# A graph network layer on one core: new engine orders in steps 0 to 4 and in the last steps, and other banks for the final differences

## The chip, the cores and the metric

The kernel runs on one core of a Trainium2 chip. Five engines of the core work side by side, each through its own list of instructions: PE (matrix products), DVE (vector work), ACT (activations, copies, scaling by a column), POOL (a second, slower vector engine) and SP (it issues the DMAs here). The engines are tied together by semaphores alone. The metric is the time of one execution in microseconds (us); less is better.

## The reference

64 graphs of N = 128 nodes, H = 256 features each. `adj` holds integers; the entries 1 to 4 are D = 4 edge labels.

```python
mask = (adj[None] == labels[:, None, None, None])
weight = mask / (sum(mask, axis=-1, keepdims=True) + EPS)
agg = einsum('dbmn,bnh->bmdh', weight, hid)      # 4 labels, 4*256 features
out = relu(agg @ Wd.T + bd)
r = sigmoid(out @ Wri.T + bri + hid @ Wrh.T + brh)
z = sigmoid(out @ Wzi.T + bzi + hid @ Wzh.T + bzh)
n = tanh(out @ Wni.T + bni + r * (hid @ Wnh.T + bnh))
y = (1 - z) * n + z * hid
result = (y - mean(y)) / sqrt(var(y) + LN_EPS) * gamma + beta
```

Inputs and result are float32, the result 64 x 128 x 256.

## The kernel before

The graphs are taken two at a time: 32 pairs. Every fp32 operand is split into a rounded part and a rest (`x_hi`, `x_lo` and so on), and a product is three passes of matmuls, high times high, high times low and low times high. ACT makes the high parts (`y_high`, `x_high`), DVE or POOL the low ones (`y_low`, `split_x`, `round_sums` and `split_o_sums` for the hidden rows).

For a pair, PE first computes `y = x @ Wd` (512 columns at a time, into `y_bank`), then sums `y` over the neighbours with the label masks (`p_products`, `p_part`, into `p_bank`), while ACT scales the sum by the ratio of the label counts (`scale`) so that the next part can be added on top. `counted` is the small product that counts neighbours per row; DVE turns the counts into `rcount` and `ratio`. DVE then adds up the labels into `out_rows` (`labels_first`, `labels_second`), PE turns these rows round into `t_bank`, and ACT takes the relu. Then come the gates: sums of products of x and of the hidden rows with the weight blocks (`product`), collected in the banks `alpha`, `beta`, `gamma`, evicted by ACT to `c_sb`; sigmoid, tanh, the mixing (`mixing` on POOL, `mixed` on DVE), and the layer norm (`norm_stats`, `norm_sums` or `centre`, then `root` on POOL, then `normalise`).

The two graphs of a pair are the two halves of a 2 x 2 block product. Pair 0 takes it plainly; later pairs take seven products of sums of blocks in place of eight (blocks A11 to S4 of the left side, B11 to T4 of the right). From step 4 on, `y` is made in this way too (`fast_step`, counter n from 1, where n is the step less 3). T1 to T4 are sums of weight blocks that POOL and ACT and DVE make during steps 0 to 4.

The work is staggered: in step i the sums of pair i are made, the gates of pair i - 2, the mixing of pair i - 3 and the norm of pair i - 4. `head` does pairs 0 and 1 (steps 0 and 1), steps 2 to 5 are written out, a loop of 6 rounds holds steps 6 to 29, steps 30 and 31 are written out, and `tail` does what remains: the gates of pairs 30 and 31, the last of them plainly in banks of its own (the functions whose names begin with `end_`).

No scheduler is at work. For each engine there is one function for a step (`head`, `step`, `fast_step`, `tail` occur once per engine) and the order of the lines in it is the order of the instructions. An engine that waits for a semaphore holds up all that stands behind it in its list. The same `fast_step` serves step 4 (n = 1) and all later ones, with `if n == 1` where they differ.

In the final pair the gate results lie in `alpha` (tanh, `end_n`) and the difference x - n (`end_d`) in `gamma`. One of the hidden products of the same pair (`end_nh`) is also copied to `gamma`, by ACT, and so DVE waits for that copy (`end_nh_ready`) before the first of the final differences.

## Time and profile before

| | us |
|---|---|
| time, median of 3 runs | 508.15 |
| lowest and highest | 507.35, 508.65 |
| span of the profiled execution | 506.2 |

The profiled execution shows a span of 506.2 us from its first to its last instruction; its own time is not listed apart. The median lies 1.95 us above this span, which is what lies around it (the launch and the end) as far as the two can be set beside each other. PE is busy for 489.2 us of the span, DVE for 429.2, ACT for 421.7 and POOL for 369.9. A busy PE is PE with a matmul in flight; matmuls overlap, so that one with 512 columns lasts 0.39 us and the next starts 0.23 us after it.

### The profile page before, as it was taken

The numbers are of one execution on the slowest core, as the hardware profiler recorded it, in microseconds if no ns is written. First come the engines' busy times: TensorE is split into PE (matmuls) and PEld (weight loads), VectorE is DVE, ScalarE is ACT, GpSimd is POOL, SyncE is SP. The second block draws the span as 40 slices with busy tenths as digits, with TensorE's granted clock in tenths as the row PEclk, the third lists the DMA queues.
The fourth block names the chain that finished last, engine by engine and source line by source line (L and its number), as shares of the span: only waits on it lengthen the run. The fifth ranks groups of instructions, "written<-read, shape, count | busy, mean of one in ns | idle before, by whom it ended". The sixth has DMA issues, their size and how long they took to land.

```text
span 506.2 us, 10651 instructions
## 1 busy us (share of the span) xinstructions
PE 489.2 (97%) x2951; PEld 444.8 (88%) x2951; DVE 429.2 (85%) x1077; ACT 421.7 (83%) x819; POOL 369.9 (73%) x369
## 2 busy tenths in 40 slices
PE   7999889999999999999999999999999999999992
PEld 3789779999999999999999999999999999999891
DVE  4899998888888898888889888888988888888867
ACT  5878788898888888888888988888888888887872
POOL 2889887777778777778877777877777787775535
PEclk9999999999999999999999999999999999999997
DMA  8310222221122221112221111222211122110111
GB/s 283 121 54 1 84 84 74 73 57 50 52 66 73 73 73 52 52 41 73 73 73 72 53 51 42 73 73 73 68 50 40 60 73 73 52 41 23 43 43 62
DMA packets 20261, 33.42 MB, mean 66 GB/s; under 512 B 2256, under 2 KB 6992, under 8 KB 20240
## 3 DMA queue, kind: packets, MB, share of 16 engines
q1 hardware_dynamic: 19872, 32.38, 19.9%
q10 hardware_dynamic: 288, 0.52, 0.3%
q8 instruction: 9, 0.15, 0.2%
q0 software_dynamic: 80, 0.26, 0.1%
q14 instruction: 12, 0.10, 0.1%
HBM read 24.77 MB, written 8.39 MB: 66 GB/s over the span
## 4 chain that ended last, share of the span: by engine, by line
PE 86%; POOL 5%; DVE 5%; issue 2%; DMA 1%; ACT 0%; SPq 0%; POOLq 0%; ACTq 0%; DVEq 0%
PE y_bank L412 25%; PE alpha L412 24%; PE gamma L412 12%; PE p_bank L449 11%; PE beta L412 10%; PE t_bank L457 3%; DMA adj_in<-in_adjT 1%; PE t_bank L438 1%; POOL x_lo L1787 1%; POOL wo_lo L1744 1%; DVE y_lo L1208 1%; POOL x_rows L1748 1%; DVE wd_lo L1214 0%; DVE mix L1415 0%; DVE masks L1183 0%
## 5 line engine op out<-in xcount | busy, mean ns | idle before, releaser
L449 PE MATMUL p_bank<-y_hi,masks 128*128 128x256 f32 x256 | 67.0, 284 | 1.1 <-DVE y_lo L1208 0.4
L449 PE MATMUL p_bank<-y_lo,masks 128*128 128x256 f32 x256 | 66.5, 282 | 0.0
L1853 POOL TENSOR_TENSOR x_lo<-x_f,x_hi 128x1024 fp32r<-128x1024 f32 x27 | 65.0, 2409 | 1.5 <-ACT x_hi L991 1.5
L1856 POOL TENSOR_TENSOR y_lo<-shared,y_hi 128x512 fp32r<-128x512 f32 x28 | 36.5, 1303 | 24.6 <-ACT y_hi L1041 24.6
L1842 POOL TENSOR_TENSOR var_eps<-mean_var,ln_eps 128x2 f32<-128x2 f32 x27 | 5.2, 194 | 65.5 <-DVE mean_var L1460 65.5
L449 PEld LDWEIGHTS p_bank<-y_hi,masks 128*128 128x128 f32 x256 | 48.1, 188 | 4.5 <-issue 1.6
L449 PEld LDWEIGHTS p_bank<-y_lo,masks 128*128 128x128 f32 x256 | 48.2, 188 | 1.3
L412 PE MATMUL y_bank<-wd_hi,x_hi 128*128 128x512 f32 x112 | 46.7, 417 | 1.4 <-DVE shared L1489 1.4
L983 ACT ACTIVATE p_bank<-p_bank,ratio 128x256 f32<-128x256 f32 x112 | 45.2, 447 | 0.0
L412 PE MATMUL y_bank<-wd_lo,x_hi 128*128 128x512 f32 x112 | 44.3, 396 | 0.0
L412 PE MATMUL y_bank<-wd_hi,x_lo 128*128 128x512 f32 x112 | 44.1, 394 | 0.0
L412 PE MATMUL alpha<-wx_hi,x_hi 128*128 128x384 f32 x122 | 41.2, 337 | 1.4 <-ACT alpha L973 1.4
L412 PE MATMUL alpha<-wx_hi,x_lo 128*128 128x384 f32 x122 | 41.2, 338 | 0.0
L412 PE MATMUL alpha<-wo_hi,o_lo 128*128 128x384 f32 x122 | 41.2, 338 | 0.0
L412 PE MATMUL alpha<-wo_hi,o_hi 128*128 128x384 f32 x122 | 41.2, 338 | 0.0
L412 PE MATMUL alpha<-wx_lo,x_hi 128*128 128x384 f32 x122 | 41.0, 336 | 0.0
L412 PE MATMUL alpha<-wo_lo,o_hi 128*128 128x384 f32 x122 | 41.0, 336 | 0.0
L1864 POOL TENSOR_TENSOR shared<-x_rows,shared 128x512 f32<-128x512 f32 x28 | 36.2, 1293 | 2.9 <-ACT shared L1050 2.9
L1431 DVE SCALAR_TENSOR_TENSOR out_rows<-p_bank,rcount,bd_rows 128x256 f32<-128x256 f32 x56 | 27.1, 483 | 13.0 <-PE p_bank L449 10.4
L1868 POOL TENSOR_TENSOR shared<-shared 128x512 f32<-128x512 f32 x28 | 36.2, 1294 | 2.2
L1871 POOL TENSOR_TENSOR y_lo<-shared,y_hi 128x512 fp32r<-128x512 f32 x28 | 36.5, 1304 | 0.0
L1848 POOL TENSOR_TENSOR o_lo<-o_sums,o_hi 128x512 fp32r<-128x512 f32 x27 | 35.0, 1295 | 0.0
(315 smaller groups left out, 1791.6 us busy)
## 6 DMA issues: line engine op xcount, KB each, us to landing
x_f<-in_xT SPq DMA_DIRECT2D x32, 256.0 KB, 2.6
x_rows<-in_x SPq DMA_DIRECT2D x32, 256.0 KB, 2.6
out<-shared SPq DMA_DIRECT2D x31, 256.0 KB, 2.0
adj_in<-in_adjT SPq DMA_DIRECT2D x32, 128.0 KB, 2.1
shared<-in_wgT SPq DMA_DIRECT2D x2, 576.0 KB, 6.3
shared<-in_wdT ACTq DMA_DIRECT2D x2, 256.0 KB, 5.5
vec_rows<-in_vectors SPq DMA_DIRECT2D x1, 512.0 KB, 6.6
shared<-in_wgT SPq DMA_DIRECT2D x2, 192.0 KB, 7.1
```

Source lines behind the costliest of these rows:

```text
L412: done = nc.tensor.matmul(dst, m, w, start=(first and t == 0), stop=(last and t == 2), skip_group_check=inside)
L449: last = nc.tensor.matmul(p_bank[:, b * H:(b + 1) * H], masks[:, k % 2, g, d, :], part[:, g, d * H:(d + 1) * H], start=first, stop=(part i ...
L457: last = nc.tensor.transpose(t_bank[:, (2 * g + c) * N:(2 * g + c + 1) * N], out_rows[:, g, c * N:(c + 1) * N], ident[:, :])
L983: nc.scalar.activation(p_bank[:, b * H:(b + 1) * H], p_bank[:, b * H:(b + 1) * H], ACT.Copy, scale=ratio[:, k % 2, g, b:b + 1]).then_inc(p ...
L1431: nc.vector.scalar_tensor_tensor(out_rows[:, g, :], p_bank[:, 0:H], rcount[:, k % 2, g, 1:2], bd_rows[:, :], ALU.mult, ALU.add).then_inc(h ...
L1842: nc.gpsimd.tensor_tensor(var_eps[:, :], mean_var[:, :, 1], ln_eps[:, :], ALU.add).then_inc(ve_ready, 1)
L1848: nc.gpsimd.tensor_tensor(*split_lo(o_lo[:, i % 2, 3:7, :], o_sums[:, 1:5, :], o_hi[:, i % 2, 3:7, :]))\
L1853: nc.gpsimd.tensor_tensor(*split_lo(x_lo[:, k % XRING, :, :], x_f[:, k % 2, :, :], x_hi[:, k % XRING, :, :])).then_inc(xlo_ready, 1)
L1856: nc.gpsimd.tensor_tensor(*split_lo(y_lo[:, EVEN, half(1)], u3_y[:, :], y_hi[:, EVEN, half(1)]))\
L1864: nc.gpsimd.tensor_tensor(from_n[:, :], x_rows[:, m % 2, :, :].rearrange("p g f -> p (g f)"), n_sb[:, :], ALU.subtract).then_inc(from_read ...
L1868: nc.gpsimd.tensor_tensor(z_part[:, :].rearrange("p (g f) -> p g f", g=2), rz_sb[:, :, 1, :], from_n[:, :].rearrange("p (g f) -> p g f", g ...
L1871: nc.gpsimd.tensor_tensor(*split_lo(y_lo[:, ODD, half(1)], u2_y[:, :], y_hi[:, ODD, half(1)]))\
```

## The change

The number and kinds of the arithmetic instructions stay as they are. What changes is their order on PE, ACT, DVE and POOL in steps 0 to 4 and from step 30 on, some waits with it, and the place of `end_d`: it moves from `gamma` to the unused halves of `y_bank[0]` (graph EVEN) and `t_bank` (graph ODD). With that, the wait for `end_nh_ready` moves from the first final difference to the instruction that reads `end_nh`. In steps 5 to 29 the order is unchanged. The core of the diff:

```diff
-        end_n, end_d, end_mix = sides(alpha[:, :]), sides(gamma[:, :]), (y_bank[0][:, 0:H], t_bank[:, 0:H])
+        end_n, end_mix = sides(alpha[:, :]), (y_bank[0][:, 0:H], t_bank[:, 0:H])
+        end_d = (y_bank[0][:, H:2 * H], t_bank[:, H:2 * H])
...
-                    if b == 0:
-                        pe.wait_ge(masks_ready, D)
-                        counted(0)
+                pe.wait_ge(masks_ready, D)
+                counted(0)
...
+                pe.wait_ge(counts_ready, 1)
+                pe.wait_ge(masks_ready, 2 * D)
+                counted(1)
                 pe.wait_ge(ylo_ready[1], 2)
                 pe.wait_ge(out_ready, 1)
                 p_products(0, 1, False)
                 y_parts(1, 1, 0, 1)
                 scaled_part(0, 1)
-                pe.wait_ge(counts_ready, 1)
-                pe.wait_ge(masks_ready, 2 * D)
-                counted(1)
...
-                p_part(i, 1, False)
...
                 y_product(y_alpha, A11, B11, True).then_inc(yp1_done, 1)
                 if n == 1:
+
+                    pe.wait_ge(ylo_ready[1], 2 * YS)
+                    pe.wait_ge(out_ready, 2 * YS - 1)
+                    p_products(YS - 1, 1, False)
...
                 evict(ODD, 0, beta, c11_ready)
-                round_sums()
                 act.wait_ge(p4_done, 2)
                 evict(EVEN, 0, alpha, c21_ready)
                 act.wait_ge(c21_ready, 2)
                 nc.scalar.activation(alpha[:, :], vec_rows[:, 0:512], ACT.Copy).then_inc(alpha_loaded, 1)
+
+                act.wait_ge(wdt_sum, 4)
+                act.wait_ge(y_done[1], 2 * YS)
+                nc.scalar.activation(wd_block(T4)[0], wd_sum_of[T4], ACT.Copy).then_inc(wdt_hi_ready, 1)
+                round_sums()
...
+                if n == 1:
+
+                    z_gate()
+                    y11_high()
+                    u3_y_copy()
+                    gamma_seed()
+                    beta_seed()
+                    y22_high()
                     x_high()
...
+                    y21_high()
+                    r_gate()
+                    u2_copy()
+                    relu_blocks()
+                    scale(i, 0)
+                    y12_high()
+                    tanh()
...
+                tanh(last - 2)
                 act.wait_ge(t_done, PAIRS)
                 act.wait_ge(p3_done, last - 1)
                 nc.scalar.activation(o_hi[:, last % 2, 0:3, :], t_bank[:, N:4 * N].rearrange("p (b n) -> p b n", b=3),
...
                 nc.scalar.activation(o_hi[:, last % 2, 3, :], t_bank[:, 0:N], ACT.Relu).then_inc(ohi_ready, 1)
                 act.wait_ge(ohi_ready, PAIRS)
                 nc.scalar.activation(t_bank[:, :], t_bank[:, :], ACT.Relu).then_inc(relu_ready, 1)
-                tanh(last - 2)
...
+                evict(EVEN, alpha, p4_done, c21_ready)
                 act.wait_ge(c11_ready, last)
                 seed((EVEN, 1), half_bias[:, :])
-                evict(EVEN, alpha, p4_done, c21_ready)
-                for ready in (c11_ready, c21_ready, c22_ready, c12_ready):
-                    act.wait_ge(ready, last)
-                act.wait_ge(zpart_ready, last - 1)
+                act.wait_ge(c11_ready, last)
+                act.wait_ge(c21_ready, last)
                 act.wait_ge(rn_ready, last - 1)
                 nc.scalar.activation(rz_sb[:, :, 0, :], c_sb[:, :, 0, 128:GATE], ACT.Sigmoid).then_inc(late_r_ready, 1)
+                act.wait_ge(c22_ready, last)
+                act.wait_ge(c12_ready, last)
+                act.wait_ge(zpart_ready, last - 1)
                 nc.scalar.activation(rz_sb[:, :, 1, :], c_sb[:, :, 1, 128:GATE], ACT.Sigmoid).then_inc(rz_ready, 1)
                 act.wait_ge(xlo_ready, last - 1)
                 end_gate((ODD, 0), end_r_ready)
+                tanh(last - 1)
                 end_gate((ODD, 1), end_z_ready)
-                tanh(last - 1)
 
                 act.wait_ge(c21_ready, last)
                 end_tanh(ODD, 2)
+                scale_norm(last - 2)
                 act.wait_ge(x_gates_done, 1)
                 nc.scalar.activation(end_nh, beta[:, 0:128], ACT.Copy).then_inc(end_nh_ready, 1)
-                scale_norm(last - 2)
...
                 weights_d(0)
-                make_masks(0, 16)
+                masks_of_first(0)
+                masks_of_first(1)
                 weights_d(1)
+                masks_of_first(2)
+                masks_of_first(3)
                 weights_d(2)
                 weights_d(3)
                 y_low(0, 0, 0)
+                count_add(0)
                 invert(0)
                 y_low(0, 0, 1)
+                ratios(0)
...
-                y_low(1, 0)
                 dve.wait_ge(pre_ready, 1)
                 dve.wait_ge(p5_done, 2)
                 dve.wait_ge(u3_ready, 1)
                 nc.vector.tensor_tensor(c_sb[:, EVEN, 1, :], gamma[:, :], u3_sb[:, :], ALU.add).then_inc(c22_ready, 1)
-                sum_labels(3, 0)
+                y_low(1, 0)
+                labels_first(3, 0)
+                sum_s1()
+                labels_second(3, 0)
+                sum_s3_s2()
                 y_low(1, 1)
-                relu_sums()
+                sum_s4_low()
+                dve.wait_ge(p3_done, 2)
+                dve.wait_ge(u2_ready, 1)
+                dve.wait_ge(rz_ready, 1)
+                nc.vector.tensor_tensor(c_sb[:, ODD, 1, :], gamma[:, :], u2_sb[:, :], ALU.add).then_inc(c12_ready, 1)
...
+                if n == 1:
+
+                    y11_low()
+                    y22_sum()
+                    labels_first(i - 1, 1)
+                    count_add()
+                    labels_second(i - 1, 1)
+                    invert()
+                    normalise()
+                else:
+                    labels_first(i - 1, 1)
+                    normalise()
+                    y11_low()
+                    y22_sum()
+                    labels_second(i - 1, 1)
+                    count_add()
+                    invert()
+                if n == 1:
+                    y21_low()
...
+                statistics(last - 2)
+                block12(last - 1)
+                mean(last - 2, 0)
+                mean(last - 2, 1)
...
-                dve.wait_ge(end_nh_ready, 1)
+                end_difference(ODD, 1)
+                end_product(ODD, 1)
                 end_mixed(ODD, 1)
                 dve.wait_ge(late_scaled, 2)
                 mixed(last - 1)
                 end_stats_of(ODD, 1)
-                moments(last - 1)
+                statistics(last - 1)
+                mean(last - 1, 0)
+                mean(last - 1, 1)
                 end_hidden(EVEN, 0, 2, p_bank[:, 0:128])
+                dve.wait_ge(end_nh_ready, 1)
+                end_hidden(EVEN, 1, 2, end_nh)
                 end_sum(EVEN, 0, 3)
-                end_hidden(EVEN, 1, 2, end_nh)
                 end_sum(EVEN, 1, 4)
                 end_mean(ODD, 1)
-                end_centre(ODD, 1)
                 centre(last - 1, 0)
                 centre(last - 1, 1)
+                end_difference(EVEN, 2)
+                end_centre(ODD, 1)
+                end_product(EVEN, 2)
                 end_mixed(EVEN, 2)
...
-                pool.wait_ge(masks_ready, 2 * D)
                 sum_blocks(2, same, 32, 1)
...
+                sum_blocks(5, up, 48)
                 split_o_sums()
-
-                sum_blocks(5, up, 48)
...
+                if n == 1:
+                    sum_blocks(i + 2, up, 64)
+                    y22_low()
+                    split_x()
+                    y12_low()
+                    mixing()
...
-                root(last - 3)
+                variance(last - 3)
                 pool.wait_ge(oshi_ready, last)
                 pool.wait_ge(p3_done, last - 2)
                 nc.gpsimd.tensor_tensor(*split_lo(o_lo[:, (last - 1) % 2, 3:7, :], o_sums[:, 1:5, :],
                                                   o_hi[:, (last - 1) % 2, 3:7, :])).then_inc(oslo_ready, 1)
+                root(last - 3)
                 mixing(last - 2)
 
                 pool.wait_ge(result_ready, 2 * (last - 2))
+                variance(last - 2)
                 root(last - 2)
                 mixing(last - 1)
 
+                variance(last - 1)
+                root(last - 1)
                 pool.wait_ge(mix_ready, last)
                 add_beta(last - 2, 1)
-                root(last - 1)
                 end_root(ODD, 1)
                 add_beta(last - 1, 2)
                 end_root(EVEN, 2)
```

PE, from the last product of step 3 into step 4, before (`p_bank<-y_hi,masks` and `y_lo,masks` are the first half of `p_part(3, 1)`, `y_bank<-wd` is the first product of step 4, `alpha<-wx` the next gate product):

```order
L412 MATMUL gamma<-wo_lo,o_hi 128x384
L449 MATMUL p_bank<-y_hi,masks 128x256
L449 MATMUL p_bank<-y_lo,masks 128x256
L449 MATMUL p_bank<-y_hi,masks 128x256
L449 MATMUL p_bank<-y_lo,masks 128x256
L412 MATMUL y_bank<-wd_hi,x_hi 128x512
L412 MATMUL y_bank<-wd_hi,x_lo 128x512
L412 MATMUL y_bank<-wd_lo,x_hi 128x512
L412 MATMUL alpha<-wx_hi,x_hi 128x384
```

And now:

```order
L413 MATMUL gamma<-wo_lo,o_hi 128x384
L413 MATMUL y_bank<-wd_hi,x_hi 128x512
L413 MATMUL y_bank<-wd_hi,x_lo 128x512
L413 MATMUL y_bank<-wd_lo,x_hi 128x512
L450 MATMUL p_bank<-y_hi,masks 128x256
L450 MATMUL p_bank<-y_lo,masks 128x256
L450 MATMUL p_bank<-y_hi,masks 128x256
L450 MATMUL p_bank<-y_lo,masks 128x256
L413 MATMUL alpha<-wx_hi,x_hi 128x384
```

The four neighbour sums moved behind the three matmuls of the first y product, to just ahead of the gate product.

ACT at the same border, before (`shared<-beta` and `shared<-alpha` are the last evictions of gates, `o_hi<-o_sums` is `round_sums`, `alpha<-vec_rows` the seed of the bank with its bias, `wd_hi<-x_rows` the high part of the weight sum T4):

```order
L965 ACTIVATE shared<-shared 128x512
L899 ACTIVATE shared<-beta 128x512
L896 ACTIVATE o_hi<-o_sums 128x512
L899 ACTIVATE shared<-alpha 128x512
L973 ACTIVATE alpha<-vec_rows 128x512
L997 ACTIVATE wd_hi<-x_rows 128x512
L1001 ACTIVATE beta<-y_bank 128x512
```

And now:

```order
L967 ACTIVATE shared<-shared 128x512
L873 ACTIVATE y_hi<-y_bank 128x512
L902 ACTIVATE shared<-beta 128x512
L902 ACTIVATE shared<-alpha 128x512
L975 ACTIVATE alpha<-vec_rows 128x512
L979 ACTIVATE wd_hi<-x_rows 128x512
L899 ACTIVATE o_hi<-o_sums 128x512
L1067 ACTIVATE beta<-y_bank 128x512
```

`round_sums` moved behind the eviction, the seed and the weight sum.

DVE in step 4, before (`mix<-mix,mean_var` is `norm_sums`, `shared<-mix,rstd` is `normalise`, `y_lo<-beta` is `y11_low`, `shared<-y_bank,shared` is `y22_sum`, `out_rows` the labels):

```order
L1423 TENSOR_TENSOR shared<-gamma,shared 128x512
L1464 SCALAR_TENSOR_TENSOR mix<-mix,mean_var,vec_rows 128x256 x2
L1470 TENSOR_TENSOR wd_lo<-x_rows,wd_hi 128x512
L1431 SCALAR_TENSOR_TENSOR out_rows<-p_bank,rcount,bd_rows 128x256
L1481 SCALAR_TENSOR_TENSOR shared<-mix,rstd,vec_rows 128x256 x2
L1485 TENSOR_TENSOR y_lo<-beta,y_hi 128x512
L1489 TENSOR_TENSOR shared<-y_bank,shared 128x512
L1436 SCALAR_TENSOR_TENSOR out_rows<-p_bank,rcount,out_rows 128x256
```

And now:

```order
L1400 BN_STATS stats<-mix 128x6 x2
L1407 BN_AGGR mean_var<-stats 128x2 x2
L1618 SCALAR_TENSOR_TENSOR mix<-mix,mean_var,vec_rows 128x256 x2
L1624 TENSOR_TENSOR wd_lo<-x_rows,wd_hi 128x512
L1549 TENSOR_TENSOR y_lo<-beta,y_hi 128x512
L1555 TENSOR_TENSOR shared<-y_bank,shared 128x512
L1523 SCALAR_TENSOR_TENSOR out_rows<-p_bank,rcount,bd_rows 128x256
L1561 TENSOR_SCALAR counts<-t_bank 128x8
L1528 SCALAR_TENSOR_TENSOR out_rows<-p_bank,rcount,out_rows 128x256
L1568 RECIPROCAL rcount<-counts 128x8
L1571 SCALAR_TENSOR_TENSOR ratio<-t_bank,rcount 128x4
L1543 SCALAR_TENSOR_TENSOR shared<-mix,rstd,vec_rows 128x256 x2
```

`y11_low` and `y22_sum` moved ahead of the labels, and `normalise` behind the counts.

## Rows read from the trace of the kernel before

**Rows 1.** Page, busy time and share of the span by engine.

```profile
PE 489.2 (97%) x2951; PEld 444.8 (88%) x2951; DVE 429.2 (85%) x1077; ACT 421.7 (83%) x819; POOL 369.9 (73%) x369
```

**Rows 2.** Page, the chain that ended last, by engine.

```profile
PE 86%; POOL 5%; DVE 5%; issue 2%; DMA 1%; ACT 0%; SPq 0%; POOLq 0%; ACTq 0%; DVEq 0%
```

**Rows 3.** Stretches: length; busy (instructions) of PE, PEld, DVE, ACT, POOL; clock, DMA.

```profile
30.00:55.00 25.00, 25.00 (x147) 22.73 (x147) 23.86 (x44) 19.65 (x41) 21.81 (x19) 1.00 0.09 27
70.00:475.00 405.00, 405.00 (x2482) 374.27 (x2481) 347.08 (x899) 352.64 (x682) 302.48 (x296) 1.00 0.19 60
495.00:506.20 11.20, 1.36 (x8) 1.03 (x6) 8.22 (x25) 2.23 (x6) 5.67 (x9) 0.70 0.19 70
```

**Rows 4.** PE in the head: start, length, instruction, idle before and releaser.

```profile
9.39 0.50 PE L498 MATMUL y_bank<-wd_lo,x_hi 128*128 128x512 f32 x1 [0.60 <-DVE wd_lo L1214]
...
17.47 0.39 PE L449 MATMUL p_bank<-y_hi,masks 128*128 128x256 f32 x1 [0.38 <-DVE y_lo L1208]
...
21.93 0.63 PE L457 MATMUL t_bank<-ident,out_rows 128*128 128x128 f32 x4 [0.15 <-DVE counts L1219]
...
27.67 0.36 PE L449 MATMUL p_bank<-y_hi,masks 128*128 128x256 f32 x1 [0.17 <-DVE out_rows L1234]
```

**Rows 5.** DVE in the head.

```profile
7.83 0.90 DVE L1183 TENSOR_SCALAR masks<-adj_in 128x256 fp32r<-128x256 int32 x4 [0.55 <-DMA adj_in<-in_adjT]
```

**Rows 6.** PE at the border of steps 3 and 4 and in step 4.

```profile
58.21 0.35 PE L449 MATMUL p_bank<-y_hi,masks 128*128 128x256 f32 x1 [0.25 <-issue]
...
58.76 0.39 PE L412 MATMUL y_bank<-wd_hi,x_hi 128*128 128x512 f32 x1
58.99 0.39 PE L412 MATMUL y_bank<-wd_hi,x_lo 128*128 128x512 f32 x1
...
60.99 0.44 PE L412 MATMUL alpha<-wx_hi,x_hi 128*128 128x384 f32 x1 [1.37 <-ACT alpha L973]
...
67.98 0.50 PE L412 MATMUL y_bank<-wd_hi,x_hi 128*128 128x512 f32 x1 [1.35 <-DVE shared L1489]
```

**Rows 7.** ACT at the same border.

```profile
59.19 0.63 ACT L896 ACTIVATE o_hi<-o_sums 128x512 fp32r<-128x512 f32 x1 [1.68 <-DVE o_sums L1352]
```

**Rows 8.** DVE there and, last, the same mixing in the loop.

```profile
57.43 0.68 DVE L1284 TENSOR_TENSOR y_lo<-y_bank,y_hi 128x512 fp32r<-128x512 f32 x1
...
60.68 1.77 DVE L1415 TENSOR_TENSOR mix<-shared 128x512 f32<-128x512 f32 x1 [1.06 <-POOL shared L1827]
...
65.87 0.86 DVE L1481 SCALAR_TENSOR_TENSOR shared<-mix,rstd,vec_rows 128x256 f32<-128x256 f32 x2
...
67.25 0.68 DVE L1489 TENSOR_TENSOR shared<-y_bank,shared 128x512 f32<-128x512 f32 x1
...
76.34 0.69 DVE L1451 TENSOR_TENSOR mix<-shared 128x512 f32<-128x512 f32 x1
```

**Rows 9.** POOL there.

```profile
60.61 1.28 POOL L1792 TENSOR_TENSOR o_lo<-o_sums,o_hi 128x512 fp32r<-128x512 f32 x1
```

**Rows 10.** Groups of the loop: busy us, mean ns, idle before, releaser.

```profile
L1842 POOL TENSOR_TENSOR var_eps<-mean_var,ln_eps 128x2 f32<-128x2 f32 x27 | 5.2, 194 | 65.5 <-DVE mean_var L1460 65.5
...
L1525 DVE SCALAR_TENSOR_TENSOR o_sums<-t_bank,o_sums 128x128 f32<-128x128 f32 x28 | 8.2, 291 | 28.7 <-ACT o_sums L1053 28.7
```

**Rows 11.** PE in the tail.

```profile
480.98 0.41 PE L412 MATMUL gamma<-wx_hi,x_hi 128*128 128x384 f32 x1 [0.62 <-POOL o_lo L1910]
```

**Rows 12.** POOL in the tail.

```profile
478.90 0.69 POOL L1893 TENSOR_TENSOR rstd<-var_eps,power 128x2 f32<-128x2 f32 x1
```

**Rows 13.** ACT in the tail.

```profile
485.03 0.62 ACT L1086 ACTIVATE shared<-shared 128x512 f32<-128x512 f32 x1
...
494.31 0.26 ACT L1166 ACTIVATE gamma<-beta 128x128 f32<-128x128 f32 x1 [0.47 <-PE beta L412]
```

**Rows 14.** DVE in the tail.

```profile
494.66 0.43 DVE L1617 TENSOR_TENSOR gamma<-x_rows,alpha 128x256 f32<-128x256 f32 x1 [0.51 <-ACT gamma L1166]
...
503.55 0.48 DVE L1643 SCALAR_TENSOR_TENSOR x_f<-y_bank,end_rstd,vec_rows 128x256 f32<-128x256 f32 x1 [0.18 <-POOL end_rstd L1899]
```

More of the change, by code:

```diff
@@ new lines, in u3_y_copy, with beta_seed @@
+                def u3_y_copy():
+                    act.wait_ge(yp7_done, up(n))
+                    if n >= 2:
+                        act.wait_ge(yl22_ready, up(n - 1))
+                    nc.scalar.activation(u3_y[:, :], y_alpha[:, :], ACT.Copy).then_inc(u3y_ready, 1)
+                def beta_seed():
+                    act.wait_ge(p1_done, up(q + 1))
+                    act.wait_ge(yl11_ready, up(n))
+                    nc.scalar.activation(beta[:, :], alpha[:, :], ACT.Copy).then_inc(beta_seeded, 1)
@@ L999, in fast_step, with y12_high @@
+                def y12_high():
+                    act.wait_ge(y12_ready, up(n))
+                    nc.scalar.activation(y_hi[:, ODD, half(1)], u2_y[:, :], ACT.Copy).then_inc(yh12_ready, 1)
                 act.wait_ge(yp1_done, up(n))
```

387 lines of the change are left out of this document (222 added, 165 removed).

## The prediction

> **What bounds the kernel now.** I first read the busy shares, then the chain of waits, then the stretches, and last PE's own list for holes. PE is busy for 489.2 of 506.2 us [rows 1], and PE makes up 86% of the chain that ended last; POOL and DVE have 5% each [rows 2]. So the time is PE's work plus the holes in it plus what follows its last matmul. The stretches say where the holes are: from 70 to 475 us PE is busy for 405.00 of 405.00 us, and in the last 11.20 us for only 1.36 [rows 3]. An order laid out anew can therefore gain only in the first 70 us and in the last 30.
>
> How a hole is measured: a matmul with 512 columns lasts 0.39 us, but the next one starts 0.23 us after it [rows 6]. A hole costs the idle time in the brackets and the 0.16 us by which the pipe had run empty. I count idle time + 0.16 throughout.
>
> **Part A, the head.** Four holes can be read: 0.60 before the first `wd_lo` product, 0.38 before a neighbour sum that waits for DVE's `y_lo`, 0.15 for the counts and 0.17 for `out_rows` [rows 4].
> - `wd_lo` for the second chunk now stands ahead of two of the four masks. The four took 0.90 us [rows 5], so it comes some 0.42 earlier. PE keeps this lead only as far as the `y_lo` at 17.47, which DVE brings earlier by about 0.38 since the same 0.42 stands in front of it there, and some hundredths go in restarts. I take 0.38, and the wait there stays about as long as it was.
> - `counted(1)` moves ahead of a wait that PE has anyway and so no longer stands behind counts: 0.15 + 0.16 = 0.31 goes.
> - The labels now have `out_rows` ready ahead of the low part and the weights: the wait of 0.17 + 0.16 = 0.33 goes.
> - PE's next matmuls after such a stop come slower than 0.23 apart; for the two that go I add 0.2, an estimate from the first matmul behind a stop (0.44 to 0.50 long in place of 0.39, [rows 6]).
> Sum 1.2 us. Lower bound nothing, if DVE, with the same work in all, meets PE late elsewhere; upper bound all four holes, 0.76 + 0.54 + 0.31 + 0.33 = 1.9.
>
> Between 30 and 55 us PE has no hole (25.00 of 25.00) and DVE is busy for 23.86 [rows 3]. I take nothing there, and DVE, with 1.14 us free, can just follow a lead of 1.2.
>
> **Part B, steps 3 to 4.** Three holes [rows 6]: 0.25 + 0.16 = 0.41 before the neighbour sum, 1.37 + 0.16 = 1.53 for the seed of `alpha`, and 1.35 + 0.16 = 1.51 for the sum `y22` that DVE makes. Together 3.45.
> - The seed waited on ACT, and ACT waited 1.68 us with `round_sums` for DVE's `o_sums` [rows 7]. The new order puts eviction and seed ahead, so the seed comes before PE asks for it: 1.53 goes. Behind it, at 61.89, POOL's `o_lo` ends [rows 9], but the first gate product asks for DVE's part alone, and so what is late next is the neighbour sum itself. PE reaches it after three more matmuls (3 x 0.23 = 0.7 us later), but DVE now does three of the `o_sums` (about 0.28 each, 8.2 us / 28 of such a group by [rows 10]) ahead of the `y_lo` that it waits for, which ended at 57.43 + 0.68 = 58.11 [rows 8] and now ends near 58.96. PE would be there at 58.50. That is 0.46 + 0.16 with no lead, and up to 1.8 if none of PE's lead of 1.2 is followed by DVE. I take 0.8.
> - `y22` ended at 67.25 + 0.68 = 67.93 [rows 8]. From in front of it go the two normalise instructions (0.86) and one label (an estimate of 0.4, about half of that), and the sum for block 12 (as long as `y22`'s, 0.68) moves into the 1.06 us that DVE waits for POOL ahead of the mixing [rows 8]. PE comes sooner too, by the 1.1 us of the two other holes. That leaves 1.51 + 1.1 - 0.86 - 0.4 - 0.68 = 0.7. ACT's `x_high` of step 3 stands one copy further ahead, and with it POOL's `x_lo` and the z_part that the mixing waits for, about 0.4. I take 0.3 as the rest, with 0.8 as the other end.
> Sum 3.45 - 0.8 - 0.3 = 2.35, say 2.4; lower bound 3.45 - 1.8 - 0.8 = 0.9, upper 3.45.
>
> **Part C, step 5.** In step 4 the normalise, the mixing and `hidden` come later on DVE and POOL, so they enter the unchanged step 5 later against PE. The loop has slack for it: POOL waits 65.5 / 27 = 2.4 us in each step for the variances, and DVE 28.7 / 28 = 1.0 us for `o_sums` [rows 10]. I charge 0.3 for one small hole; bounds 0 and 0.6.
>
> **Part D, steps 6 to 29.** Nothing is added. A step is full of PE's work, so a lead that gets there is kept.
>
> **Part E, POOL in the tail.** PE waits 0.62 for `o_lo` [rows 11]. POOL did the power (0.69) ahead of it [rows 12], and this now comes behind. `o_lo` starts about 0.65 earlier (the 0.69 less a drain), and of PE's hole of 0.78 some 0.1 is left: gain 0.65. The power ends 1.3 later, which is an `o_lo` [rows 9]; behind it come only DVE's normalise and POOL's next mixing, and that waits for the late tanh of [rows 13] anyway. Bounds 0.5 and 0.78.
>
> **Part F, behind PE's last matmul.** After it DVE's list is nearly full and its last instruction starts at 503.55 [rows 14]. The wait of 0.51 us for the copied `end_nh` [rows 14] goes, as the first difference has its own bank. ACT's tanh of pair 29 stood behind three relu copies (485.03, [rows 13]) and comes some 1.2 earlier, with the mixing of that pair. The split of the final differences fills drains between dependent instructions, about 0.1 us each, five of them. Sum 0.51 + 0.5 + a little = 1.1. The lower bound is 0.5 (the wait alone). The upper is 1.6: POOL's last `end_rstd`, which the last instruction waits for by 0.18 [rows 14], is then the bound.
>
> **Sum.** 1.2 + 2.4 - 0.3 + 0.65 + 1.1 = 5.05 us. Against the profiled execution this makes a span of 501.15; the median is 1.95 above the span, so 508.15 - 5.05 = 503.1 us.
>
> **A rule weighed.** DVE's mixing took 1.77 us at 60.68, while POOL's `o_lo` ran from 60.61 to 61.89; the same instruction took 0.69 at 76.34 [rows 8, 9]. So work of DVE that is laid beside POOL's can grow by 1.08 us. The Trainium skill ("SBUF — State Buffer", section "Who interferes with whom") says that a VectorE instruction with two SBUF inputs and a GpSimd instruction that reads SBUF take one pair of ports by turns, and the one issued later stands until the other ends. By that rule the trace agrees: the mixing ended 0.56 us behind `o_lo`, which is nearly its own length. It speaks against this change, which moves many such instructions of both engines at once; the next paragraph prices it.
>
> **Rivals.**
> 1. *Collisions eat half.* Part of the moved DVE work (weights, mixing, `x_f` and `wd` sums) meets POOL newly. Each meeting costs up to 1.08 [rows 8]; two or three of them on the path of parts A and B take 2.4. For it: DVE is within 1.14 us of full between 30 and 55 [rows 3]. Against it: the same number of such instructions met before too, and most DVE instructions read PSUM. Time 503.1 + 2.4 = 505.5.
> 2. *The loop swallows the lead.* The steps could be paced by a chain over DVE, ACT and POOL from step to step, and PE only look full. Then A to C give nothing, and only the tail remains: 508.15 - 0.65 - 1.1 = 506.4. Against it: slack of 1.0 and 2.4 us per step [rows 10].
> 3. *All holes go.* A and B at their upper bounds, no charge in step 5, give 1.9 + 3.45 + 0.65 + 1.1 = 7.1, so 501.0.
> 4. *Slower: the lag stays.* DVE and POOL enter the loop later against PE by what part B moves behind, about 1.3 us of normalise and label, and DVE has only 1.0 per step to take it in. If the lag is passed on from step to step (normalise waits for the mixing, which waits for POOL, which waits for tanh), PE has a hole in each step. It decides from 5.05 / 26 = 0.19 us a step on; with 1.3 - 1.0 = 0.3 and the 0.16 of a restart, 0.46 x 26 = 12 us, the time is 508.15 - 5.05 + 12 = 515.
>
> **Chances.** A change under 0.3% (1.5 us) can't be told from none here, so faster is below 506.6 and slower above 509.7. Forecast (503.1, by itself 501.5 to 504.8) 0.50, all faster. Rival 1 0.20, of it 0.16 faster, 0.04 same. Rival 2 0.12, half faster, half same. Rival 3 0.08, faster. Rival 4 0.10, of it 0.02 same and 0.08 slower. Together faster 0.80, same 0.12, slower 0.08. A range from 500.9 to 506.7 leaves out rival 4, a part of rival 2 and the lower edge of rival 3.
>
> **What would show it.** Right: the seed of `alpha` stands ahead of PE in step 4, with no bracket of over a microsecond left in PE's list before 70 us; the wait for `o_lo` in the tail is under 0.2; the first final difference waits for nothing; the stretch of the loop is as full as before and begins some 3.3 us earlier. Wrong: a hole in PE's list that returns in each round of the loop (rival 4), a new wait of over 1 us in steps 2 to 5 with a DVE instruction ahead of it that lasts twice its usual time (rival 1), or a loop whose steps start as late as before (rival 2).

## The result and the profile after

The changed kernel takes 501.75 us (median of 4 runs, 501.12 to 502.53), the kernel before 507.86 us (4 runs beside them, 507.35 to 508.65). The ratio is 0.9875, 95% interval 0.9857 to 0.9892, so 5.5 to 7.3 us are gone. The forecast was 503.1 us (5.05 us gone), with 500.9 to 506.7 as its range.

The page of the changed kernel, its first line, busy time by engine, and the chain by engine:

```profile
span 499.3 us, 10649 instructions
PE 488.6 (98%) x2951; PEld 445.3 (89%) x2951; DVE 426.1 (85%) x1077; ACT 421.5 (84%) x819; POOL 369.8 (74%) x369
...
PE 88%; POOL 4%; DVE 3%; issue 2%; DMA 1%; ACT 1%; SPq 0%; POOLq 0%; DVEq 0%; ACTq 0%
```

PE's busy time is as before [rows 1], and the span is 6.9 us shorter: what went is holes and the end. The stretches of the changed kernel, with the columns of [rows 3]:

```profile
55.00:70.00 15.00, 14.99 (x91) 13.32 (x90) 14.24 (x35) 13.85 (x28) 13.94 (x15) 1.00 0.31 98
70.00:470.00 400.00, 399.72 (x2446) 368.45 (x2445) 342.75 (x889) 347.90 (x672) 299.12 (x291) 1.00 0.19 60
490.00:499.30 9.30, 0.79 (x5) 0.47 (x3) 6.57 (x22) 1.54 (x5) 4.76 (x8) 0.68 0.23 85
```

From 55 to 70 us PE is now full; the same stretch before, where PE was busy for 12.02 of 15.00 us:

```profile
55.00:70.00 15.00, 12.02 (x67) 9.65 (x66) 13.68 (x31) 11.56 (x21) 12.37 (x11) 1.00 0.23 72
```

From 70 to 470 it is short of full by 0.28 us, which the loop before did not show. The rows of PE's own list in the changed kernel that answer to [rows 4, 6, 11], with the columns start, length, instruction, idle time before and its releaser:

```profile
16.48 0.38 PE L450 MATMUL p_bank<-y_hi,masks 128*128 128x256 f32 x1 [0.20 <-DVE y_lo L1262]
...
56.10 0.29 PE L450 MATMUL p_bank<-y_hi,masks 128*128 128x256 f32 x1
...
56.75 0.42 PE L413 MATMUL alpha<-wx_hi,x_hi 128*128 128x384 f32 x1
...
62.14 0.44 PE L413 MATMUL y_bank<-wd_hi,x_hi 128*128 128x512 f32 x1
...
77.61 0.50 PE L413 MATMUL y_bank<-wd_hi,x_hi 128*128 128x512 f32 x1 [0.25 <-DVE shared L1555]
...
85.96 0.38 PE L450 MATMUL p_bank<-y_hi,masks 128*128 128x256 f32 x1
...
475.23 0.44 PE L413 MATMUL gamma<-wx_hi,x_hi 128*128 128x384 f32 x1
```

The neighbour sum, the gate product behind the seed and the product that waits for `y22` (56.10, 56.75 and 62.14) have no bracket left, nor has the product in the tail that waited for `o_lo`. A small stop remains at 56.75, which starts 0.29 us after the sum ahead of it, where 0.12 is usual; DVE's `o_lo`, for which this product waits too, ended at 56.60. What is new stands at 77.61, in step 5, and at 85.96, at the start of step 6 (no bracket, but it starts 0.37 us after the product ahead of it, where 0.17 is usual).

To see where the time went, I take the start of the same matmul in the two traces and subtract: the lead of PE over the kernel before. It grows where a hole goes and falls where one opens.

| stretch (times of before) | lead at its end | change | forecast |
|---|---|---|---|
| up to the first y product, 6.8 us | 0.34 | +0.34 | 0 |
| head, to 12 us (part A) | 0.59 | +0.25 | (in the next row) |
| head, 12 to 29 us (part A) | 2.07 | +1.48 | 1.2 for both |
| steps 2 and 3, to 57 us | 2.39 | +0.32 | 0 |
| step 4, to 69 us (part B) | 5.90 | +3.51 | 2.4 |
| steps 5 and 6, to 97 us (part C) | 5.04 | -0.86 | -0.3 |
| loop, to 470 us (part D) | 5.04 | 0 | 0 |
| wait for o_lo, 481 us (part E) | 5.72 | +0.68 | 0.65 |
| the rest, to the end of the span (part F) | 6.90 | +1.18 | 1.1 |

The first 0.34 is not the change's: in eleven further profiles of kernels with the same code there it lay between -0.54 and +0.36. The next 0.25 can't be told from such differences either: the trace of tail_only (below), whose start is that of the kernel before, is 0.40 us ahead of the one trace of the kernel before at 12 us, and from there to 470 us it stays at 0.38 to 0.45. So some 0.4 us of a lead can belong to the one execution of the kernel before that is compared with, and what stands of part A is the 1.48. This profiled run was also the fastest of its four (501.12 us).

### The profile page after: what moved, and what is told of

It reads as the page before. It is cut to its first block, busy times and chain, and to the rows that moved or that the text cites. A ratio compares the mean times of both kernels' runs of the same rounds, so it can differ in the third digit from the quotient of the medians.

```text
span 499.3 us, 10649 instructions
## 1 busy us (share of the span) xinstructions
PE 488.6 (98%) x2951; PEld 445.3 (89%) x2951; DVE 426.1 (85%) x1077; ACT 421.5 (84%) x819; POOL 369.8 (74%) x369
## 4 chain that ended last, share of the span: by engine, by line
PE 88%; POOL 4%; DVE 3%; issue 2%; DMA 1%; ACT 1%; SPq 0%; POOLq 0%; DVEq 0%; ACTq 0%
PE y_bank L413 26%; PE alpha L413 24%; PE gamma L413 12%; PE p_bank L450 12%; PE beta L413 10%; PE t_bank L458 3%; DMA adj_in<-in_adjT 1%; PE t_bank L439 1%; POOL shared L2073 0%; POOL x_lo L2002 0%; PE y_bank L499 0%; PE mix L413 0%; POOL x_f L1887 0%; DVE wx_lo L1252 0%; POOL shared L2018 0%
```

## The experiments

All are compared with runs of the kernel before on the same chip; the lead is always against the one trace of the kernel before.

**The two parts alone.** One kernel (start_only) is the changed kernel with each engine's `tail` and the line of `end_d` taken from the kernel before, the other (tail_only) the kernel before with those of the changed one. The line of `end_d` in start_only against the changed kernel (tail_only has the reverse against the kernel before):

```diff
-        end_n, end_mix = sides(alpha[:, :]), (y_bank[0][:, 0:H], t_bank[:, 0:H])
-        end_d = (y_bank[0][:, H:2 * H], t_bank[:, H:2 * H])
+        end_n, end_d, end_mix = sides(alpha[:, :]), sides(gamma[:, :]), (y_bank[0][:, 0:H], t_bank[:, 0:H])
```

> The new orders of steps 0 to 4, with the tail and the bank of the final differences as before. In the changed kernel's trace PE is 5.04 us ahead from step 6 on. Theory A (the two parts add up): the loop keeps the 5.04 us, of which 0.34 stood already before the first product and may be an accident of that run, and the tail gives nothing: 4.7 to 5.1 us under 507.9, so 503.0 us. Rival B (the tail's waits take a part of the lead back, because POOL's and DVE's chain there hangs on work that does not come earlier): only 4.0 us, 503.9 us.

> The steps 0 to 5 as before, with the new tail and the new bank. In the changed kernel PE gains 0.69 us at the wait for o_lo and the end after PE's last matmul is 1.2 us shorter. Theory A (the parts add up): 1.8 to 1.9 us, 506.0 us, and the wait for o_lo under 0.1. Rival B (a part of the shorter end comes from DVE and POOL entering the tail earlier, with the start): 1.2 us, 506.7 us.

Measured: 503.16 us for the start alone (ratio 0.9906, 0.9889 to 0.9922) and 506.11 us for the tail alone (0.9963, 0.9949 to 0.9977), beside 507.97. These are 4.8 and 1.9 us; together 6.7, where both at once give 6.1 to 6.3, a difference within these intervals. The traces say it more closely: with the start alone PE's lead in the loop is 4.89 us and stays so to the end; with the tail alone it goes from 0.39 to 1.08 at the wait for `o_lo`. Theory A holds for both.

**The neighbour sum back at the end of step 3.**

```diff
                 product(gamma, S4, B22).then_inc(p3_done, 1)
+                p_part(i, 1, False)
...
-                    pe.wait_ge(ylo_ready[1], 2 * YS)
-                    pe.wait_ge(out_ready, 2 * YS - 1)
-                    p_products(YS - 1, 1, False)
```

> The changed kernel, with the first half of the neighbour sum p_part(3,1) put back to the end of step 3 on PE; all else as changed. DVE's y_lo for it ended at 55.94 in the changed kernel and PE would ask at 55.40, so a hole of 0.54 + 0.16 = 0.70 us opens there. Theory A (DVE and POOL, not PE, set when step 5 ends, where PE loses 0.83 us in two holes anyway): these two holes shrink by as much, the lead in the loop stays within 0.3 us of 5.04, and the time is 501.8 to 502.1 us. Rival B (each hole of PE counts in full): the lead in the loop falls to 4.3 us and the time is 502.5 us.

PE's list of this kernel at that place:

```profile
55.72 0.34 PE L413 MATMUL gamma<-wo_lo,o_hi 128*128 128x384 f32 x1
56.55 0.36 PE L450 MATMUL p_bank<-y_hi,masks 128*128 128x256 f32 x1 [0.49 <-issue]
```

The hole is there (0.49 + 0.16). From 57 us (before) on, where the lead of this run was 1.90, it rose to 4.22 in the loop, by 2.32; in the changed kernel it rose by 2.65 and in its repetition (below) by 2.61. So 0.3 of the 0.65 us was lost: step 4 gave 3.00 in place of 3.51, and step 5 took back 0.66 in place of 0.84. As the theories were put, 4.22 is B's lead (4.3) and 502.02 us A's time; but this run stood 0.5 us behind the changed kernel's trace already at 57 us, so the growth from there is the measure. By it the loss is at theory A's bound of 0.3, and B's 0.7 did not come. The time is 0.3 to 0.5 us above the changed kernel, which the runs alone would not resolve.

**The seed behind round_sums again.**

```diff
                 evict(ODD, 0, beta, c11_ready)
+                round_sums()
                 act.wait_ge(p4_done, 2)
...
-                round_sums()
```

> The changed kernel, with ACT's round_sums again ahead of the eviction and the seed at the end of step 3. The o_sums are there at 56.14, so the seed ends near 58.4 where PE asks at 56.6: a hole of about 1.8 us opens before the first gate product of step 4. Theory A (part of a lead of PE in step 4 is given back in step 5, where DVE and POOL are late by 0.83): the step 5 holes shrink to nothing, the lead in the loop falls by 1.0 us, the time is 502.8 us. Rival B (each hole counts in full): the lead falls by 1.8 us, 503.6 us.

ACT and PE of this kernel:

```profile
56.38 0.63 ACT L899 ACTIVATE o_hi<-o_sums 128x512 fp32r<-128x512 f32 x1 [1.61 <-DVE o_sums L1436]
56.92 0.58 ACT L902 ACTIVATE shared<-alpha 128x512 f32<-128x512 f32 x1
57.53 0.60 ACT L976 ACTIVATE alpha<-vec_rows 128x512 f32<-128x512 f32 x1
```

```profile
58.19 0.45 PE L413 MATMUL alpha<-wx_hi,x_hi 128*128 128x384 f32 x1 [1.24 <-ACT alpha L976]
```

It is the wait of [rows 7], 1.61 here and 1.68 there. From 57 us to the loop the lead rose by 1.47 where the changed kernel's rose by 2.63, so 1.16 of a hole of 1.40 is lost. The hole was smaller than expected (1.8) and theory A's loss of 1.0 is nearer than B's, which is the whole hole; but step 5 still lost 0.73 and so did not shrink to nothing. The time is 502.79 us.

**Normalise first again in step 4.**

```diff
                 if n == 1:
-                    y11_low()
-                    y22_sum()
                     labels_first(i - 1, 1)
-                    count_add()
+                    normalise()
+                    y11_low()
+                    y22_sum()
                     labels_second(i - 1, 1)
+                    count_add()
                     invert()
-                    normalise()
```

> The changed kernel, with DVE's list in step 4 again in the loop's order: one label and the two normalise instructions (0.48 + 0.88 by the changed trace) ahead of y11_low and the y22 sum. The sum ended at 62.03 and PE asked at 62.14, so a hole of about 1.3 us opens before the product that needs its bank. Theory A (step 5's holes are the price of putting normalise late): with normalise early, r_gate and the y22 of step 5 come sooner against PE, both holes of step 5 (0.83) go, and the lead in the loop falls by only 0.5 us, time 502.3 us. Rival B: the holes of step 5 stay and the lead falls by 1.3 us, 503.0 us.

DVE and PE of this kernel in step 4:

```profile
61.21 0.47 DVE L1523 SCALAR_TENSOR_TENSOR out_rows<-p_bank,rcount,bd_rows 128x256 f32<-128x256 f32 x1
62.17 0.88 DVE L1543 SCALAR_TENSOR_TENSOR shared<-mix,rstd,vec_rows 128x256 f32<-128x256 f32 x2 [0.49 <-POOL rstd L1985]
62.96 0.68 DVE L1549 TENSOR_TENSOR y_lo<-beta,y_hi 128x512 fp32r<-128x512 f32 x1
63.56 0.68 DVE L1555 TENSOR_TENSOR shared<-y_bank,shared 128x512 f32<-128x512 f32 x1
```

```profile
64.30 0.50 PE L413 MATMUL y_bank<-wd_hi,x_hi 128*128 128x512 f32 x1 [1.45 <-DVE shared L1555]
```

The wait is 1.45 us, for normalise now also stands for POOL's `rstd` (0.49). The lead from 57 us to the loop rose by 1.24, so 1.4 us is lost, and step 5 still lost 0.65. Theory A falls: without the late normalise of step 4, steps 5 and 6 still lose 0.65 of 0.84. The time is 503.11 us. Within the changed kernel this order is worth 1.4 us.

**Step 5, first try: four masks ahead of the mixing.** DVE waits 1.19 us for POOL there.

```diff
                     mask(i, 0)
                     mask(i, 1)
+                    if n == 2:
+                        mask(i, 2)
+                        mask(i, 3)
                     dve.wait_ge(zpart_ready, up(j + 1))
...
-                    mask(i, 2)
+                    if n > 2:
+                        mask(i, 2)
```

> The changed kernel, with DVE's four label masks of step 5 all ahead of the mixing, into the 1.19 us that DVE waits there for POOL; two of them stood behind it. In step 5 of the changed kernel PE loses 0.52 us for the y22 sum of DVE and 0.31 us for POOL's y_lo. Theory A (both holes are the DVE and POOL lag that step 4 hands on, and the mixing is late by POOL): two masks are 0.42 us of DVE, so the first hole shrinks to 0.1 and the second goes; the lead in the loop rises from 5.04 to 5.6 us, the time falls by 0.6 to 501.1 us. Rival B (the loop's own chain takes the lead back in the next step): a hole of 0.5 us opens in step 6, and the time stays 501.7 us.

DVE and POOL of this kernel:

```profile
70.54 1.98 DVE L1535 TENSOR_SCALAR masks<-adj_in 128x256 fp32r<-128x256 int32 x4
72.44 0.69 DVE L1608 TENSOR_TENSOR mix<-shared 128x512 f32<-128x512 f32 x1
```

```profile
70.72 1.45 POOL L2023 TENSOR_TENSOR shared<-shared 128x512 f32<-128x512 f32 x1
```

Four masks took 1.98 us where [rows 5] has 0.90: they met POOL's multiplication and ended 0.35 us behind it. The mixing began 0.2 us later still against PE, the loss was 0.9 us, and the time is 501.64 us. It is theory B's time, but not by B's way, for no further hole opened in step 6 (the one at its start was 0.31, as before): it is rival 1's collision.

**Step 5, second try: one label behind the y22 sum.**

```diff
                 else:
-                    labels_first(i - 1, 1)
+                    if n > 2:
+                        labels_first(i - 1, 1)
                     normalise()
                     y11_low()
                     y22_sum()
+                    if n == 2:
+                        labels_first(i - 1, 1)
                     labels_second(i - 1, 1)
```

> The changed kernel, with one label of DVE in step 5 (0.47 us) behind the y22 sum instead of ahead of normalise. PE waited 0.52 there for the sum. The four masks in a row did not help, since they took 1.98 us beside POOL's z_part in place of 0.89; this label reads PSUM and stands where POOL is idle or in x_lo. Theory A: the first hole of step 5 shrinks to 0.1, the second from 0.31 to at most 0.3, the lead in the loop rises by 0.4 to 0.6 us, 501.2 us. Rival B (the loop's chain takes it back in steps 5 and 6): the first hole goes and the second grows by as much, 501.7 us.

Measured 501.32 us (ratio 0.9863, 0.9845 to 0.9880). Step 5 lost 0.28, but in this profile the head had gone otherwise:

```profile
18.81 1.24 DVE L1327 TENSOR_TENSOR vec_rows<-vec_rows,x_rows 128x256 f32<-128x256 f32 x1
```

```profile
18.49 1.27 POOL L1898 TENSOR_TENSOR wo_lo<-shared,wo_hi 128x384 fp32r<-128x384 f32 x1
```

```profile
21.01 0.66 PE L458 MATMUL t_bank<-ident,out_rows 128*128 128x128 f32 x4 [0.64 <-DVE out_rows L1294]
```

The bias sum, 0.41 us long in the changed kernel, met POOL's weights and took 1.24; the label behind it came late. Then the masks met POOL's `x_lo` and took 1.99 in place of 0.89, and PE waited again, for the `y_lo` behind them:

```profile
21.78 1.99 DVE L1237 TENSOR_SCALAR masks<-adj_in 128x256 fp32r<-128x256 int32 x4
```

```profile
24.51 0.47 PE L413 MATMUL y_bank<-wd_hi,x_hi 128*128 128x512 f32 x1 [0.29 <-DVE y_lo L1262]
```

PE's lead at 29 us was 0.71 where it was 1.45 to 2.07 in all others with this head. So the run was repeated beside the changed kernel itself.

> The changed kernel itself once more, beside the next two on the same chip, to see how much of the lead differs from one execution to the next. In eight profiles that hold the new start, PE's lead at 29 us was 0.7 to 2.1 us and the lead lost in step 5 was 0.6 to 0.9 us. Theory A (the head differs with the landing of its first transfers and with what DVE and POOL happen to meet): the loop's lead is again within 4.4 to 5.1 us and step 5 loses 0.7 to 0.9 us. Rival B (the losses of step 5 fall where the lead at 29 us is small): with a lead of 2 us at 29 us step 5 loses 0.85, with 1.5 us 0.6.

> The kernel of the label moved behind the y22 sum in step 5, once more. In its first profile the head was 1.4 us slower than in the other runs by a collision of DVE with POOL, so its small loss in step 5 (0.28 us in place of 0.84) could come from the smaller lead. Theory A (the label is the cause): with a lead of 1.5 to 2.1 us at 29 us, step 5 still loses no more than 0.35 us and the loop's lead is 0.4 us above that of the changed kernel with the same lead at 29 us. Rival B (the smaller lead was the cause): step 5 loses 0.6 us or more.

The changed kernel: 501.55 us, lead 1.45 us at 29 us, 5.22 ahead of the holes of step 5, 4.39 in the loop: 0.83 lost, as in its first profile with the larger lead. Theory A's figures hold, the 4.39 at their lower edge, and rival B's 0.6 did not come. Theory A's cause holds in part only: this head did not start late by a landing, for the first product came 0.90 us after the `x_lo` that it needs, right behind PE's own preparatory products on zeros. The label moved: 501.18 us, lead 1.59, 5.35 and 4.96: 0.39 lost. PE's list where it waited 0.25 (+ 0.16) before:

```profile
77.49 0.40 PE L413 MATMUL y_bank<-wd_lo,x_hi 128*128 128x512 f32 x1
77.73 0.50 PE L413 MATMUL y_bank<-wd_hi,x_hi 128*128 128x512 f32 x1
```

The first hole is gone; what is left is mostly the second. So the label is the cause, though the 0.39 misses theory A's 0.35 by a little. With it the kernel is, by the trace, some 0.4 us ahead of the changed one; the times (501.18 and 501.32 against 501.55 and 501.75) point the same way and do not settle it.

**The counts back in their old places.**

```diff
+                    if b == 0:
+                        pe.wait_ge(masks_ready, D)
+                        counted(0)
-                pe.wait_ge(masks_ready, D)
-                counted(0)
...
                 scaled_part(0, 1)
+                pe.wait_ge(counts_ready, 1)
+                pe.wait_ge(masks_ready, 2 * D)
+                counted(1)
```

> The changed kernel, with PE's two neighbour counts of the head back in their old places (the first between the two halves of the first y product, the second behind the scaled sum of pair 0). Theory A (what their move gives is the restart of PE behind a count, 0.2 to 0.3 us each, and no wait): the lead gained between 12 and 29 us is 1.0 to 1.2 us in place of 1.5, the time 502.1 us. Rival B (the move takes the wait for counts away, as the prediction had it for the second): a wait for counts of 0.15 or more shows at the transposes near 20.8 us, and the rest of the gain stays 1.2 us.

Between 12 and 29 us the lead grew by 1.26, in the changed kernel by 1.48, and no wait for counts showed: theory A's direction, 0.2 in size where it said 0.3 to 0.5, and not its time. Before 12 us this kernel gained more than the others, and its loop's lead (4.69) and time (501.67 us) are not behind. So PE's move of the counts is worth 0.2 at most and does not show in the time. The wait for counts at the transposes, 0.15 in [rows 4], is gone although PE counts where it did before: the lead rises by 0.31 there. DVE now makes the counts between the two labels, ahead of the `y_lo` behind which they stood:

```profile
19.78 0.15 DVE L1274 TENSOR_SCALAR counts<-t_bank 128x8 f32<-128x8 f32 x1
```

**The differences in gamma again**, with the wait in front.

```diff
-        end_n, end_mix = sides(alpha[:, :]), (y_bank[0][:, 0:H], t_bank[:, 0:H])
-        end_d = (y_bank[0][:, H:2 * H], t_bank[:, H:2 * H])
+        end_n, end_d, end_mix = sides(alpha[:, :]), sides(gamma[:, :]), (y_bank[0][:, 0:H], t_bank[:, 0:H])
...
+                dve.wait_ge(end_nh_ready, 1)
                 end_difference(ODD, 1)
...
-                dve.wait_ge(end_nh_ready, 1)
                 end_hidden(EVEN, 1, 2, end_nh)
```

> The changed kernel, with the final differences again in the gamma bank and the wait for end_nh again before the first of them; the other orders of the tail as changed. In the changed kernel DVE starts that difference at 488.28, and ACT's end_nh copy ends at 489.42, so DVE would stand for 1.15 us. Theory A (behind PE's last matmul the chain over DVE sets the end): the stretch from PE's last matmul to the end grows by 0.9 to 1.1 us and the time to 502.7 us. Rival B (POOL's list sets the end, its last root already comes 0.46 us after DVE could use it): at most 0.5 us, 502.2 us or less.

DVE of this kernel, and of the changed kernel at the same place:

```profile
489.98 0.43 DVE L1757 TENSOR_TENSOR gamma<-x_rows,alpha 128x256 f32<-128x256 f32 x1 [1.13 <-ACT gamma L1220]
```

```profile
488.28 0.42 DVE L1758 TENSOR_TENSOR t_bank<-x_rows,alpha 128x256 f32<-128x256 f32 x1
...
496.68 0.48 DVE L1788 SCALAR_TENSOR_TENSOR x_f<-y_bank,end_rstd,vec_rows 128x256 f32<-128x256 f32 x1 [0.46 <-POOL end_rstd L2069]
```

The time is 503.18 us (0.9889 to 0.9921 of before). Its span is 5.2 us under that of before, of which PE's lead at its last matmuls is 5.10; in the changed kernel the two are 6.9 and 5.58. So the stretch behind PE is 1.2 us longer with the old bank, somewhat more than theory A's 0.9 to 1.1. Without the bank nothing is left of what part F gives, for the other orders of the tail give nothing there by themselves: ACT now does `scale_norm` ahead of the copy, so the old wait would be 1.13 and not the 0.51 of [rows 14]. What the bank gives in the old order was not run.

## Why the prediction came out as it did

The direction, the gains of parts A, B, E and F and the loop's silence were right. The total was 1 us too small by the times. By the trace, A and B came out 1.4 to 1.6 us above their terms and steps 2 and 3, put at nothing, gave 0.32; part C took 0.56 more than its term. That these misses cancel in part was luck, so the total is nearer than its terms.

- *Part A.* Forecast 1.2, measured 1.73, of which the 1.48 between 12 and 29 us came again in the other profiles with this head (1.46 to 1.50), except for 1.26 with the counts put back and none in the one with the two collisions. The step that failed is "PE keeps this lead only as far as the `y_lo` at 17.47, which DVE brings earlier by about 0.38". I took DVE's list there as the limit, but DVE itself stood for PE just ahead of it, as this row of the kernel before shows:

```profile
15.81 0.48 DVE L1231 SCALAR_TENSOR_TENSOR out_rows<-p_bank,rcount,bd_rows 128x256 f32<-128x256 f32 x1 [0.91 <-PE p_bank L449]
```

  So DVE's `y_lo` came earlier by PE's own lead: the changed kernel's lead is 1.00 ahead of this sum and 0.99 at it, and in the nine other profiles with PE's counts in the new place leads of 0.37 to 1.09 pass it whole. And [rows 4] miss a fifth stop, at 13.09 us, which was worth 0.4 us with the slow start behind it. PE waited there for a `y_lo` that stood behind `ratio` in DVE's list, a multiplication of four columns that took 0.84 beside POOL's `x_lo`. Now that `y_lo` comes first, and `ratio` takes 0.15. Before, on DVE, POOL and PE, and last DVE now:

```profile
11.59 0.84 DVE L1224 TENSOR_TENSOR ratio<-rcount,counts 128x4 f32<-128x4 f32 x1
```

```profile
11.12 1.29 POOL L1755 TENSOR_TENSOR x_lo<-x_f,x_hi 128x512 fp32r<-128x512 f32 x1 [8.51 <-ACT x_hi L830]
```

```profile
13.09 0.39 PE L449 MATMUL p_bank<-y_hi,masks 128*128 128x256 f32 x1
```

```profile
11.89 0.15 DVE L1282 TENSOR_TENSOR ratio<-rcount,counts 128x4 f32<-128x4 f32 x1
```

  The 0.31 for the counts went, but not by the move of `counted(1)`, to which I gave it: DVE's new order takes that wait away, and PE's move is worth 0.2 at most. The wait for `out_rows` went as forecast.
- *Steps 2 and 3.* Nothing was forecast, 0.32 came (0.30 to 0.34 in every profile with this head). The step that failed is "Between 30 and 55 us PE has no hole (25.00 of 25.00)": PE counts as busy while a matmul is in flight, so a stop shorter than the overlap of two matmuls does not show in that share. 0.24 us stand at one product of the kernel before, which starts 0.32 us after the one ahead of it, where 0.17 is usual, with a slow start behind it. It waits for ACT to evict its bank, which ended at 52.63; in the changed kernel that eviction ends 0.37 us ahead of the product. PE and ACT before:

```profile
52.36 0.34 PE L412 MATMUL gamma<-wo_lo,o_hi 128*128 128x384 f32 x1
52.68 0.44 PE L412 MATMUL alpha<-wx_hi,x_hi 128*128 128x384 f32 x1
```

```profile
52.03 0.60 ACT L956 ACTIVATE shared<-alpha 128x512 f32<-128x512 f32 x1
```

- *Part B.* Forecast 2.4, measured 3.51, just above its upper bound of 3.45. The seed and the `y22` terms are shown by their own experiments (1.16 and 1.4 us net of what step 5 gives back). The step that failed is the rest of 0.8 + 0.3 that I left for the neighbour sum and for `y22`. DVE's `y_lo` for the sum ended at 55.94, 2.17 us earlier than before although three of the `o_sums` now stand ahead of it, and the sum at 56.10 shows no wait: DVE followed PE's lead in full, where the 0.8 allowed for a part that it would not follow (it is as full as before, 23.80 of 25.00 us from 30 to 55; what gave it the room was not taken apart). And the mixing ahead of `y22`, which had taken 1.77 us beside POOL [rows 8] and whose length I had taken over, took its plain one. DVE's rows:

```profile
55.26 0.68 DVE L1358 TENSOR_TENSOR y_lo<-y_bank,y_hi 128x512 fp32r<-128x512 f32 x1
...
57.12 0.69 DVE L1511 TENSOR_TENSOR mix<-shared 128x512 f32<-128x512 f32 x1
```

  In POOL's list `sum_blocks(5)`, sums of blocks of x, now stands there and `o_lo` starts only at 58.90.
- *Part C.* Forecast -0.3 with 0.6 as the worst, measured -0.86 in two holes of PE (77.61 and 85.96), outside the bounds. That DVE and POOL enter step 5 late, and that the slack of the loop takes it up, was right: no hole comes back in later rounds, and rival 4 is out. But 0.6 was too low a bound, and of the three that I named (normalise, the mixing, `hidden`) the late normalise is not what it hangs on: the experiment with normalise first shows the holes still there. The first is DVE's list, since one label (0.47) out of the way closes it; the mixing ahead of it waited for POOL:

```profile
71.73 0.70 DVE L1605 TENSOR_TENSOR mix<-shared 128x512 f32<-128x512 f32 x1 [1.19 <-POOL shared L2018]
```

  The second, at the start of step 6 and 0.2 to 0.4 us in all these runs, is a wait for POOL's `y_lo`: in all eleven profiles with the new start the sum begins 0.24 us (0.33 and 0.34 in two) after that instruction ends, and 0.65 us after it in the kernel before. What makes POOL late there stays open.

```profile
84.40 1.32 POOL L2024 TENSOR_TENSOR y_lo<-shared,y_hi 128x512 fp32r<-128x512 f32 x1
```

- *Part E.* 0.65 against 0.68, in the changed kernel and with the tail alone. POOL's rows show the exchange of the power and `o_lo` [rows 12]:

```profile
473.74 1.30 POOL L2080 TENSOR_TENSOR o_lo<-o_sums,o_hi 128x512 fp32r<-128x512 f32 x1
475.00 0.69 POOL L2063 TENSOR_TENSOR rstd<-var_eps,power 128x2 f32<-128x2 f32 x1
```

- *Part F.* 1.1 against 1.18, but made up otherwise: I had 0.51 for the bank and 0.5 for drains and the earlier tanh; in the new order all of it, 1.2, is gone without the bank. That POOL's last root becomes the bound, which the prediction had at its upper end, was right (0.46 us of wait at the last instruction, 0.18 before).
- *The rivals.* Rival 2 is out: the loop keeps the whole lead. Rival 3 (501.0) came nearer than the forecast of 503.1: all holes of step 4 did go, but steps 5 and 6 take 0.86 back. Rival 1 was right in kind and wrong in size: the masks in the head met POOL, which no longer waits for them,

```profile
11.96 1.70 DVE L1237 TENSOR_SCALAR masks<-adj_in 128x256 fp32r<-128x256 int32 x4
```

  and took 1.70 in place of 0.88 us, without a hole in PE behind it. Meetings also went: the two `ratio` of the head took 0.84 and 0.86 us and now take 0.15 and 0.20. New meetings cost PE's lead in the head 1.4 us in one of eleven profiles with this head (the bias sum and the masks behind it) and nothing that shows in the ten others. The rule that the Trainium skill states for a VectorE instruction with two SBUF inputs ("SBUF — State Buffer", section "Who interferes with whom") agrees with the bias sum: it has two such inputs, started behind POOL's weights and ended 0.29 us behind them. The masks have one, so what they show is not that case of the rule.

## What to carry to other kernels

Before an engine's list is taken as the limit of a step, look at what that engine waited for just ahead: if it is the engine that one wants to speed up, the lead passes through. A busy share of 100% does not say that there is no stop: look at the distance between the starts as well. An order that is changed before a steady loop is paid for at the first unchanged step, so read the first two rounds of the loop for what is handed on. And a wait that is filled with work of DVE beside POOL is no free place: price the work at the length it has beside POOL.

## What the runs showed of the hardware

Masks (a comparison from integer to float, four of 128x256) took 0.88 to 0.90 us with POOL idle or waiting, and 1.69 to 2.00 us where POOL worked beside them (in the head of all eleven profiles with the new start, and again in label_late_5 and masks_first). A multiplication of four columns (the first `ratio`) took 0.84 us in the kernel before, begun 0.47 us behind POOL's `x_lo`, and 0.15 in the changed kernel. A sum of 128x256 in DVE took 1.24 and 0.41 us, the same instruction in the same place of two executions of one kernel (label_late_5 and its repetition): 1.24 where POOL's weights had begun 0.3 us ahead of it, 0.41 where they began 0.1 us behind it. The first product of the kernel differed by up to 0.9 us between executions (lead -0.54 to +0.36), which is more than several of the edits are worth. In nine of thirteen profiles it began 0.10 to 0.11 us after DVE's `x_lo`, which follows the landing of x (at 4.92 to 5.69 us); in the other four it began 0.03 to 0.05 us behind the start of the last of PE's own twelve preparatory products on zeros. These started 0.43 us apart at first and 0.22 later, and the change came after four of them in one execution and not before the last in another. PE's gain between 12 and 29 us repeated to 0.04 us in nine profiles.
